# Transposing DMAs in place of TensorE transposes in an attention and feed-forward kernel on eight cores

## The diff under test

The attention outputs are combined straight into the staging tile and stored untransposed, in another layout of `s_at`; the loads of `s_at` become transposing DMAs. The turns' transposes and copies go; a transposing DMA from `BT` to `RR[:, 1]`, SBUF to SBUF, takes their place for each tile. The chunk `ci == 15` and pass 7 run tile by tile, all eight weight pieces under each tile. Part of the code on the gate's order on VectorE changes with it.

```diff
-            if k == 3 and g >= 2:
+            if k == 3 and g >= 1:
...
-                steps.append(("t", g - 2))
+                if g <= NP:
+                    steps.append(("st", g - 1))
-    s_at = dscr("s_at", (H, 128, TOK), BF16)
+    s_at = dscr("s_at", (2, 128, H, 8, 128), BF16)
# sync engine, at_load
-                sp.dma_start(
-                    out=RR[:, g, 4 * hb:4 * hb + 4, :],
-                    in_=s_at.ap()[4 * hb:4 * hb + 4, :, 1024 * g:1024 * g + 1024].transpose([1, 0, 2])
+                sp.dma_start_transpose(
+                    out=RR[:, g, 4 * hb:4 * hb + 4, :].rearrange("p h (t q) -> p (h t) q", t=8),
+                    in_=s_at.ap()[g, :, 4 * hb:4 * hb + 4].rearrange("q h t c -> q (h t c)")
                 ).then_inc(at_ld[hb], 16)
...
-                    sp.wait_ge(ot_dv, ev[1] + 1)
-                    sp.dma_start(out=s_at.ap()[n, :, 512 * i:512 * i + 512],
-                                 in_=OT[slot]).then_inc(at_st[slot], 16)
+                    sp.wait_ge(comb_dv, 2 * ev[1] + 2)
+                    sp.dma_start(out=s_at.ap()[i // 2, :, n, 4 * (i % 2):4 * (i % 2) + 4, :],
+                                 in_=OT[slot].rearrange("p (t c) -> p t c", t=4)).then_inc(at_st[slot], 16)
# sync engine, the turns
+            def turn_tile(g, tt):
+                sp.wait_ge(yn_dv, 8 * g + tt + 1)
+                sp.dma_start_transpose(out=RR[:, 1, :, 128 * tt:128 * tt + 128],
+                                       in_=BT[:, tt, :]).then_inc(tn_ld[tt], 16)
+
+            for tt in range(8):
+                if tt == 7:
+                    for pc in range(4):
+                        w_load(128 + pc)
+                sp.wait_ge(o_pe, 120 + tt + 1)
+                turn_tile(0, tt)
+                sp.wait_ge(o_ac, 120 + tt + 1)
+                stage_store(s_a.ap()[8 + tt], tt, 7, None)
+            for pc in range(4, 8):
+                w_load(128 + pc)
...
-                    sp.wait_ge(t2_pe, 32)
                     for tt in range(1, 8):
+                        sp.wait_ge(tn_ld[tt], 16)
                         a_load(1, tt)
...
+                    if p == 7:
+                        for tt in range(8):
+                            if tt == 7:
+                                for pc in range(4):
+                                    w_load(192 + pc)
+                            sp.wait_ge(f_pe, F_FIRST[7] + tt + 1)
+                            turn_tile(1, tt)
+                            sp.wait_ge(f_dv, 56 + tt + 1)
+                            stage_store(s_f.ap()[tt], tt, c, None)
+                        for pc in range(4, 8):
+                            w_load(192 + pc)
+                        continue
# TensorE
-                    for j in range(4):
-                        mm = pe.transpose(pbt[7][:, 128 * j:128 * j + 128], OB[(4 * g + j) % 8], ident[:])
-                    mm.then_inc(t_pe, 1)
-
-            def turn_part(g, tt, grp):
...
-                for k in range(8):
-                    kt = 8 * grp + k
-                    mm = pe.transpose(pbt[grp][:, 128 * k:128 * k + 128],
-                                      BT[:, tt, kt * 128:kt * 128 + 128], ident[:])
-                mm.then_inc(t2_pe, 1)
...
+                    if ci == 15:
+                        for tt in range(8):
+                            pe.wait_ge(o_ac, 8 * 14 + tt + 1)
+                            for pc in range(8):
+                                if tt == 0:
+                                    pe.wait_ge(w_ld[pc], 16 * 16)
+                                mm = out_part(1, 15, pc, tt)
+                                if pc == 7:
+                                    mm.then_inc(o_pe, 1)
+                                elif tt == 7:
+                                    mm.then_inc(w_pe, 1)
+                        continue
# gate(g, tt)
-                pe.wait_ge(t2_ac, turn_count(g, tt, 3, "ac"))
-                pe.wait_ge(t2_dv, turn_count(g, tt, 3, "dv"))
+                pe.wait_ge(tn_ld[tt], 16 * (g + 1))
...
-                    if tt < 7:
-                        for grp in range(4):
-                            turn_part(g, tt + 1, grp)
                     gate(g, tt)
...
-                    if p == F_LAST:
+                    if p in (7, F_LAST):
                         for tt in tiles:
                             for pc in range(8):
                                 if tt == tiles[0]:
                                     pe.wait_ge(w_ld[pc], 16 * (16 + p + 1))
-                                base(p, pc, tt)
+                                mm = base(p, pc, tt)
+                                if p == 7 and tt == 7 and pc < 7:
+                                    mm.then_inc(w_pe, 1)
# VectorE, combine
-                if g >= 2 and hf == 0:
-                    v.wait_ge(t_pe, g - 1)
+                if g >= 4 and hf == 0:
+                    v.wait_ge(at_st[g % 4], 16 * (g // 4))
                 for j in range(2):
-                    last = v.scalar_tensor_tensor(OB[(4 * g + 2 * hf + j) % 8], of[:, j, 2, 0:128],
+                    last = v.scalar_tensor_tensor(OT[g % 4][:, 256 * hf + 128 * j:256 * hf + 128 * j + 128],
+                                                  of[:, j, 2, 0:128],
```

More of the change, by code:

```diff
@@ L132 @@
         _user[bank] = F_FIRST[p] + j
-TURN_COPY = {}
-for g in range(2):
-    for tt in range(8):
-        for grp in range(4):
[L138 to L144, removed]
 def p_col(r, j):
@@ L241, in build_nc @@
         comb_dv = sem("comb_dv")
-        t_pe = sem("t_pe")
-        ot_dv = sem("ot_dv")
         at_st = [sem(f"at_st{i}") for i in range(4)]
@@ L262, in build_nc @@
         wag_ld = sem("wag_ld")
-        t2_pe = sem("t2_pe")
-        t2_ac = sem("t2_ac")
-        t2_dv = sem("t2_dv")
+        tn_ld = [sem(f"tn_ld{i}") for i in range(8)]
         ga_pe = sem("ga_pe")
@@ L302, in build_nc @@
               .rearrange("p (j x c) -> p j x c", j=2, x=3) for i in range(3)]
-        OB = [XREG[:, 21104 + 128 * i:21232 + 128 * i] for i in range(8)]
         AST = [XREG[:, 512 * i:512 * i + 512] for i in range(8)]
@@ L353, in at_load @@
                     sp.wait_ge(at_st[slot], 16 * count)
-                sp.dma_start(
-                    out=RR[:, g, 4 * hb:4 * hb + 4, :],
-                    in_=s_at.ap()[4 * hb:4 * hb + 4, :, 1024 * g:1024 * g + 1024].transpose([1, 0, 2])
+                sp.dma_start_transpose(
+                    out=RR[:, g, 4 * hb:4 * hb + 4, :].rearrange("p h (t q) -> p (h t) q", t=8),
+                    in_=s_at.ap()[g, :, 4 * hb:4 * hb + 4].rearrange("q h t c -> q (h t c)")
                 ).then_inc(at_ld[hb], 16)
             for ev in ATT:
-                if ev[0] == "t":
+                if ev[0] == "st":
                     n, i = PIECES[ev[1]]
                     slot = ev[1] % 4
-                    sp.wait_ge(ot_dv, ev[1] + 1)
-                    sp.dma_start(out=s_at.ap()[n, :, 512 * i:512 * i + 512],
-                                 in_=OT[slot]).then_inc(at_st[slot], 16)
+                    sp.wait_ge(comb_dv, 2 * ev[1] + 2)
+                    sp.dma_start(out=s_at.ap()[i // 2, :, n, 4 * (i % 2):4 * (i % 2) + 4, :],
+                                 in_=OT[slot].rearrange("p (t c) -> p t c", t=4)).then_inc(at_st[slot], 16)
                     if ev[1] == NP - 3:
@@ L673, in tensor_program @@
                     ci = 8 * g + c
+                    if ci == 15:
+                        for tt in range(8):
[8 more added lines that the diff above has]
+                                    mm.then_inc(w_pe, 1)
+                        continue
                     for pc in range(8):
-                        wi = 8 * ci + pc
                         pe.wait_ge(w_ld[pc], 16 * (ci + 1))
@@ L687, in tensor_program @@
                                 pe.wait_ge(of_ac, 4 * NP)
-                            elif pc == 0 and tt == 7:
-                                pe.wait_ge(ot_dv, NP)
                             mm = out_part(g, ci, pc, tt)
@@ L692, in tensor_program @@
                                 mm.then_inc(o_pe, 1)
-                                if ci == 15 and 3 <= tt <= 6:
-                                    turn_part(0, 0, tt - 3)
                             elif tt == 7:
@@ L723, in base @@
                     bank = F_PASS[p][3][F_PASS[p][2].index(tt)]
-                    if pc == 0 and F_PREV[p, tt] is not None and p != 8:
+                    if pc == 0 and F_PREV[p, tt] is not None and not (p == 8 and tt >= 4):
                         pe.wait_ge(f_dv, F_PREV[p, tt] + 1)
+                    elif pc == 0 and tt < 4:
+                        pe.wait_ge(o_ac, 120 + tt + 1)
                     elif pc == 0 and 4 <= tt < 7:
@@ L758, in tensor_program @@
                                 adapted(p, tt)
-                                if p == 7 and 3 <= tt <= 6:
-                                    turn_part(1, 0, tt - 3)
                         if late and pc == 1:
@@ L853, in scalar_program @@
```

(9 more changed lines are left out.)

## The program it belongs to

```python
def attn(x):                                   # _L0_attn_ref
    Q = (x @ Wq.T).reshape(B, S, H, DH).transpose(0, 2, 1, 3)
    K = x @ Wk.T
    V = x @ Wv.T
    Qr = Q * cos + rotate_half(Q) * sin        # K likewise
    out = sliding_window_attn(Qr, Kr, V, SCALE, 512)   # sigmoid scores, row-normalised, blended windows
    return out.transpose(0, 2, 1, 3).reshape(B, S, HD) @ Wo.T

def ffn(x):                                    # _L0_ffn_ref
    base = x @ W_base.T + b_base
    gate = softmax(xf @ W_gate.T)
    thr = sigmoid(xf @ W_thr + b_thr[0]) * 0.125
    w = (gate - thr[:, None]) * (gate >= thr[:, None])      # normalised over the experts
    h = einsum('nd,erd->ner', xf, A_w)
    return base + einsum('ner,ne,eor->no', h, w, B_w) * 2.0

x = x + layernorm(attn(layernorm(x)))
x = x + layernorm(ffn(layernorm(x)))
```

## Where the time went without the edit

| | |
|---|---|
| median of 3 runs | 3314.0 us (3313.56 to 3335.9) |
| profiled execution | 3332.48 us; span of its slowest core 3330.9 us, the other die 3309.2 to 3312.2 us |
| TensorE busy | 3261.4 us, 98% of the span |
| VectorE, ScalarE busy | 1535.8 us (46%), 997.5 us (30%) |
| chain of work that ended last | TensorE 96%, VectorE 2%, DMA 1% |
| DMA moved | 456.69 MB, mean 137 GB/s |
| granted TensorE clock | 0.995 of full on the other cores, 0.986 on this one |

### Profiler output for the unedited kernel

The page is one execution under the profiler, slowest core; times in us unless marked ns, Lnnn a source line. Parts: engine busy times, 40 slices in busy tenths (PEclk is TensorE's granted clock), DMA queues, the critical chain, the costliest instruction groups (busy, mean ns, idle before and its releaser), DMA issues.

```text
span 3330.9 us, 57032 instructions; the slowest of 8 cores (3309.0 to 3330.9 us)
## 1 busy us (share of the span) xinstructions
PE 3261.4 (98%) x19984; PEld 1714.2 (51%) x19984; DVE 1535.8 (46%) x4293; ACT 997.5 (30%) x1774; POOL 81.9 (2%) x161
## 2 busy tenths in 40 slices
PE   4999999999999999999999999999999999999997
PEld 4765555555555555544444444444644444644443
DVE  5846666666666666641010135310365512234345
ACT  3645665665665665631010101010300000200002
POOL 1000000000000000000000000000000000000000
PEclk9889999999999999999999999999999999999999
DMA  9927768767666766776233487642566533278897
GB/s 163 159 33 101 97 94 109 98 92 108 94 91 90 104 95 99 116 235 166 90 103 90 105 243 174 170 122 89 164 150 165 150 90 86 90 224 256 277 276 229
DMA packets 132037, 456.69 MB, mean 137 GB/s; under 512 B 15152, under 2 KB 58800, under 8 KB 113328
## 3 DMA queue, kind: packets, MB, share of 16 engines
q0 software_dynamic: 16464, 145.44, 32.5%
q1 hardware_dynamic: 104928, 257.26, 24.9%
q10 hardware_dynamic: 10368, 50.34, 5.2%
HBM read 506.14 MB, written 159.38 MB: 200 GB/s over the span
## 4 chain that ended last, share of the span: by engine, by line
PE 96%; DVE 2%; DMA 1%; DVEq 0%; issue 0%; another core or an unknown queue 0%; POOL 0%; ACT 0%; ACTq 0%; SPq 0%; POOLq 0%
PE pb L532 27%; PE pb L590 26%; PE pb L729 26%; PE pb L641 5%; PE pb L625 3%; DMA BIG<-xin 1%; PE pb L711 1%; PE pb L574 1%; PE pb L576 1%; PE pb L557 1%; PE pb L667 1%; PE pb L651 1%; PE pb L621 1%; PE pb L619 1%; PE pb L738 1%; DVE stx L949 1%
## 5 line engine op out<-in xcount | busy, mean ns | idle before, releaser
L532 PE MATMUL pb<-BIG,WREG 128*128 128x512 bf16 x4096 | 1059.7, 382 | 0.0
L729 PE MATMUL pb<-WREG,BIG 128*128 128x512 bf16 x4096 | 905.3, 379 | 0.0
L590 PE MATMUL pb<-WREG,BIG 128*128 128x512 bf16 x4096 | 885.3, 379 | 0.0
L729 PEld LDWEIGHTS pb<-WREG,BIG 128*128 128x128 bf16 x4096 | 400.5, 98 | 481.4
L590 PEld LDWEIGHTS pb<-WREG,BIG 128*128 128x128 bf16 x4096 | 400.4, 98 | 481.5
L532 PEld LDWEIGHTS pb<-BIG,WREG 128*128 128x128 bf16 x4096 | 382.6, 98 | 323.1 <-issue 30.4
L843 ACT ACTIVATE WREG<-pb 128x512 bf16<-128x512 f32 x704 | 415.6, 599 | 274.8 <-PE pb L625 223.0
L1124 DVE BATCH_NORM_STATS2 XREG<-XREG 128x6 f32<-128x512 bf16 x128 | 88.4, 694 | 694.4 <-ACT XREG L878 694.3
L878 ACT CAST XREG<-pb 128x512 bf16<-128x512 f32 x128 | 75.0, 586 | 718.8 <-PE pb L590 717.7
L853 ACT COPY XREG<-pb 128x387 f32<-128x387 f32 x512 | 246.6, 482 | 143.7 <-PE pb L641 142.0
L641 PEld LDWEIGHTS pb<-XREG,WREG 128*128 128x128 bf16 x3072 | 219.3, 98 | 114.1 <-issue 5.6
(11 more groups left out here) (108 smaller groups left out, 2028.3 us busy)
## 6 DMA issues: line engine op xcount, KB each, us to landing
WREG<-s_w SPq DMA_DIRECT2D x296, 512.0 KB, 5.0
WREG<-wq POOLq DMA_DIRECT2D x32, 1024.0 KB, 10.6
s_w<-wo POOLq DMA_DIRECT2D x32, 1024.0 KB, 27.4
s_w<-wb POOLq DMA_DIRECT2D x32, 1024.0 KB, 27.1
y<-XREG ACTq DMA_DIRECT2D x48, 512.0 KB, 9.7
BIG<-xin POOLq DMA_DIRECT2D x20, 1024.0 KB, 60.3
s_at<-WREG SPq DMA_DIRECT2D x128, 128.0 KB, 9.7
BIG<-s_at SPq DMA_DIRECT2D x16, 1024.0 KB, 16.3
```

Source lines behind the costliest of these rows:

```text
L532: mm = pe.matmul(bank[:], lhs[:, kt * 128:kt * 128 + 128], BT[:, x0:x0 + 4, kt * 128:kt * 128 + 128], start=(kt == 0), stop=(kt == KT - 1))
L590: mm = pe.matmul(pb[tt][:], RR[:, g, 4 * pc + k, 128 * tt:128 * tt + 128], WP[pc][:, 512 * k:512 * k + 512], start=(pc == 0 and k == 0), s ...
L729: mm = pe.matmul(pb[bank][:], RR[:, 1, 4 * pc + k, 128 * tt:128 * tt + 128], WP[pc][:, 512 * k:512 * k + 512], start=(pc == 0 and k == 0), ...
```

## A guess before measuring

TensorE was taken to bound the kernel where the change acts, until a DMA ends later. 3314 - 74 (transposes) + 18 (waits) = 3258 us; predicted 3260 us, 8 times in 10 between 3235 and 3340.

## Timing with the edit

Change in run time: -0.95%.

The changed kernel takes 3285.0 us against 3314.0 us, a ratio of 0.9905 (95% interval 0.9886 to 0.9923).

A forecast was written before the change was run, and what follows sets the result against it.

The forecast's parts named there:

- the 74 us of the forecast: Gain expected from 1,024 transposes leaving TensorE: 42 us for the attention outputs' 512 and 32.2 us for the turns' 512.
- the 18 us of waiting: Total given back: each turn idling 5 to 10 us for DMAs, plus 1 to 2 us twice for late weight pieces.
- TensorE sets the time where the change acts, so what leaves it shortens the kernel: In the stretches touched, TensorE bounds; work leaving it shortens the kernel until a DMA ends later; ScalarE and VectorE copies worth nothing.
- The 512 transposes of the attention outputs are worth 42 us: Attention: 49.4 us of transposes leave TensorE, some returning as bubbles; 32 us at 63 ns each, 42 us taken.
- The 512 transposes of the turns are worth 32 us: Two turns: their 512 transposes, 32.2 us busy on TensorE, leave and are counted in full.
- Each turn idles 5 to 10 us for its DMAs: Turns: last transposition lands after 20 to 25 us behind four weight loads; seven gates cover 15 us; 5 to 10 us idle.
- The attention loads are early enough, no wait there: Output projection: attention loads start several pieces before needed, the second half's have a whole chunk row; no wait expected.
- A weight piece wanted 6 us after its slot comes free may cost 1 to 2 us twice: Chunks run tile by tile: last weight piece wanted about 6 us after its slot frees, against 5.0 us to land.
- 1 MB every 16.3 us, 67 us idle a turn: Turns: transposing DMAs pass one after another, 67 us idle each, kernel 3374 us; slower by over 1% was given 0.18.

## Review

### Why the prediction was right on direction and range, and wrong in four of its terms

The forecast was 3260 us with a range of 3235 to 3340 us; measured were 3285.0 us, a ratio of 0.9905 (0.9886 to 0.9923). The range holds and the direction is right. But the gain is 29 us where 54 us were forecast, and a gain of over 1% was given a chance of 0.68; it came out at 0.95%.

The main cause of the missing gain is one wait: for the second output projection chunk TensorE idles 22.4 us (on core 2, as are all stages and waits below where no other core is named), because the eight transposing loads of attention outputs ahead of that chunk's weight loads hold the sync engine, which issues both, for 61.1 us. With those eight made plain, in the same place and with the same bytes, the issue took 4.7 us, the wait was 1.5 us, and the kernel ran in 3262.7 and 3268.4 us. That these times come near the forecast is in part luck: the transposes were worth 57 us, not the 74 us of the forecast, and of the 18 us of waiting that it allowed for the turns and the chunks before them 0.8 us came. The two errors nearly cancel.

- **"TensorE sets the time where the change acts, so what leaves it shortens the kernel": right.** TensorE was busy without a gap in attention and in the turns; attention became 25.4 us shorter, and the turns' part alone took 3290 us (ratio 0.9926).
- **"The 512 transposes of the attention outputs are worth 42 us": mis-sized; they were worth 28 us.** Their group showed 49.4 us busy, 96 ns each, since a group of four is counted to the modelled end of its last matmul, 0.39 us, while the next matmul starts 0.22 us after the group's first. Start to start, in the timeline of the kernel before, they are 128 x 0.22 = 28 us:

```profile
706.31 0.39 PE L651 MATMUL pb<-ident,XREG 128*128 128x128 bf16 x4
706.53 1.03 PE L532 MATMUL pb<-BIG,WREG 128*128 128x512 bf16 x4
```

  The last three of the 128 groups came after the attention stage's end. So the stage should shrink by 27.5 us, less 2.2 us of new waiting for the first weights, which is 25.3 us against 25.4 us measured.
- **"The 512 transposes of the turns are worth 32 us": mis-sized too; they were worth 28.6 us.** A row of 32 shows 1.95 us, but the gate behind it starts 1.79 us after the row's first; a row of 8 shows 0.61 us, and what follows starts after 0.45 us. With 4 rows of 8 and 7 of 32 that is 14.3 us in the first turn, and as much in the second, as these lines of the kernel before show (slowest core):

```profile
2337.58 0.61 PE L667 MATMUL pb<-ident,BIG 128*128 128x128 bf16 x8
...
2338.03 1.03 PE L590 MATMUL pb<-WREG,BIG 128*128 128x512 bf16 x4
...
2341.51 1.95 PE L667 MATMUL pb<-ident,BIG 128*128 128x128 bf16 x32
...
2343.30 2.16 PE L711 MATMUL pb<-XREG,BIG 128*128 128x137 bf16 x32
```

  The stage with the second turn became 13.5 us shorter, which is 14.3 less the 0.8 us that its last gate waited. The stage with the first turn has 22.4 us of idle, 3 us of low clock behind it, 14.3 us of transposes less, and 1.9 us less for the last attention transposes and the wait before them: 9.2 us longer, against 9.0 us measured.
- **"Each turn idles 5 to 10 us for its DMAs": far too large.** On core 2 the first turn did not wait and the second waited 0.8 us; with the turns' part alone a core waited at most 5.0 us in two turns. The estimate took 20 to 25 us to landing from a plain load of 16.3 us. The transposing DMAs of the first turn landed after 6.7 us (median), and the last one, behind four weight loads, after 11.4 us.
- **"The attention loads are early enough, no wait there": this step failed.** The loads themselves are early, by 440 us for the second half. What waited were the weights behind them in the same program. Spreading the eight over the first eight chunks cut the wait for weights on core 2 from 24.6 to 6.0 us and the time to a ratio of 0.9868 (0.9834 to 0.9903). With the attention part of the change alone the kernel stood at 3309.0 to 3312.8 us (ratio 0.9990), its gain eaten by waits of 17.5 to 28.6 us, by core, the longest on the core that set the time.
- **"A weight piece wanted 6 us after its slot comes free may cost 1 to 2 us twice": not seen;** on core 2 no wait for weights appears at either of the two chunks that run tile by tile.
- **The slower side, "1 MB every 16.3 us, 67 us idle a turn": did not happen.** In the first turn the DMAs went out every 6.9 us, each but the last issued in 4.7 to 5.5 us; the last took 9.3 us.

Eight transposing DMAs one after another held the sync engine 48.0 us when gpsimd's loads of 2.1 MB were put off (the kernel took 3273.1 and 3277.2 us), 61.1 us with them; so other traffic adds to the hold, but is not most of it. Issued by the scalar engine instead, five of them held that engine 97.7 us and the kernel took 3324.8 us (one run). What the hold consists of inside the issuing engine no run here shows.

### What to carry to other kernels

Count a transposing DMA twice, as a transfer and as busy time of the engine that issues it, about 5 us a megabyte here, more beside other traffic; then look at what stands behind it in that engine's program, not only at who reads its data. Put such DMAs where that engine has slack. And price groups of matmuls, small ones above all, by the distance from start to start in the timeline, not by a group's busy time.

### What the runs showed of the hardware

A transposing DMA of 1 MB, SBUF to SBUF, took 4.7 to 5.5 us to issue with little else queued. A plain load of 1 MB from HBM, in the kernel with the eight loads made plain, took 0.6 us (eight in 4.7 us); in the kernel before, with another layout of the source, eight took 20.9 us. The Trainium skill, "DMA: Bandwidth & Descriptors", section "Issuing engines are not separate DMA queues", says that the time to initiate a DMA is usually small relative to the DMA itself; for the transposing one the trace disagrees, 4.8 us of issue within 6.7 us to landing (medians of the first turn's first seven, core 2).

Eight in a row from HBM took 48.0 us to issue with gpsimd's loads away; 8.4 MB over that time is an estimated 175 GB/s. The Trainium skill, "Advanced Engine Details and Errata", section "X-Bar Transpose (TRN2)", expects 350 to 400 GB/s and calls them as fast as regular DMAs; here the measurement decides, at half of that. All DMAs together moved 172 to 213 GB/s in the changed kernel between 1425 and 1465 us, beside 290 GB/s over 60 us with the eight as plain loads.

Idle time cost a little more than itself here. The windows over the idle stretch and behind it, core 2 of the changed kernel (behind the window's length come TensorE's busy time and matmuls; the granted clock is third from the end):

```profile
1465.00:1475.00 10.00, 0.00 (x0) 0.00 (x0) 0.00 (x0) 0.00 (x0) 0.00 (x0) 0.62 1.00 160
1475.00:1485.00 10.00, 0.00 (x0) 0.00 (x0) 0.00 (x0) 0.00 (x0) 0.00 (x0) 0.50 0.93 207
1485.00:1495.00 10.00, 9.43 (x31) 3.71 (x32) 0.00 (x0) 0.00 (x0) 0.00 (x0) 0.68 0.94 330
1495.00:1505.00 10.00, 10.00 (x48) 4.51 (x46) 0.00 (x0) 0.00 (x0) 0.00 (x0) 1.00 0.63 220
```

In the idle stretch the granted clock fell from 1.00 to 0.50, the lower level (1.2 GHz, half of 2.4), and the first 31 matmuls took 9.7 us instead of 31 x 0.216 = 6.7 us, 3 us more.
